# Attention pass of an attention-and-experts kernel, reordered across four engines

**Trace summary.** One profiled execution on the slowest core, in us unless ns is written; L12 is line 12 of the kernel. 1 busy time (PEld: TensorE's weight loads), 2 busy tenths in 40 slices (PEclk: granted clock), 3 DMA queues, 4 the chain that ended last, 5 costly groups with the idle time before them and its releaser, 6 DMA issues.

```text
span 753.7 us, 15450 instructions
## 1 busy us (share of the span) xinstructions
PE 620.4 (82%) x4746; PEld 424.4 (56%) x4746; DVE 512.0 (68%) x1934; ACT 419.9 (56%) x1013; POOL 470.7 (62%) x400
## 2 busy tenths in 40 slices
PE   5899988889987972577899999999999999999200
PEld 3556655565554641355576777777777777777100
DVE  3989898999987661454576666666666666666163
ACT  2543635335353330355687778878778777888200
POOL 3232387888777867254207778787787877888400
PEclk9999998999999885698899999999999999999755
DMA  9836677695774855376647888888887878887799
GB/s 298 298 96 191 181 219 234 196 291 197 224 214 149 263 168 203 107 233 213 195 135 137 137 141 144 141 140 139 141 139 143 139 134 136 145 142 107 140 412 388
DMA packets 121459, 140.40 MB, mean 186 GB/s; under 512 B 22626, under 2 KB 110210, under 8 KB 120834
## 3 DMA queue, kind: packets, MB, share of 16 engines
q1 hardware_dynamic: 88816, 97.29, 43.0%
q0 software_dynamic: 29040, 38.68, 28.7%
q10 hardware_dynamic: 3522, 3.44, 1.6%
HBM read 79.19 MB, written 64.89 MB: 191 GB/s over the span
## 4 chain that ended last, share of the span: by engine, by line
PE 57%; DVE 15%; issue 6%; POOL 6%; ACT 5%; DMA 4%; another core or an unknown queue 4%; SPq 2%; POOLq 0%; ACTq 0%; DVEq 0%
PE psD L1206 13%; PE psK L1173 12%; PE psQ L1173 12%; PE psT L1144 6%; POOL xlist_scratch L580 3%; SPq L511 2%; PE psV L1193 2%; PE psT L1193 2%; DMA W<-acc_scratch 2%; DVE stats L786 2%; DVE W L836 1%; DMA acc_scratch<-arena 1%; PE psK L1222 1%; ACT W L713 1%
## 5 line engine op out<-in xcount | busy, mean ns | idle before, releaser
L641 POOL DMA_INDIRECT acc_scratch<-arena x159 | 248.9, 1566 | 96.4 <-DMA acc_scratch<-arena 48.0
L580 POOL DMA_INDIRECT xlist_scratch<-list_row,dest x128 | 136.8, 1069 | 69.8 <-DMA list_row<-xrow_scratch 36.4
L1013 DVE COPY arena<-psT 128x512 f16<-128x512 f16 x191 | 80.9, 424 | 97.2 <-PE psT L1144 68.4
L1206 PE MATMUL psD<-W,arena 128*128 (+1 forms) x955 | 138.2, 276 | 2.7 <-issue 2.7
L1173 PE MATMUL psQ<-W,arena 128*128 (+1 forms) x570 | 111.8, 334 | 15.9 <-issue 15.1
L1173 PE MATMUL psK<-W,arena 128*128 (+1 forms) x576 | 113.1, 334 | 11.8 <-issue 11.5
L1206 PEld LDWEIGHTS psD<-W,arena 128*128 128x128 f16 x955 | 86.7, 99 | 10.5 <-issue 2.9
L1043 DVE TENSOR_TENSOR arena<-arena 128x64 f16<-128x64 f32 x191 | 42.9, 225 | 59.1 <-ACT arena L672 38.2
L1173 PEld LDWEIGHTS psQ<-W,arena 128*128 128x128 f16 x570 | 51.1, 99 | 51.4 <-issue 18.8
L672 ACT ACTIVATE arena<-arena 128x192 f16<-128x192 f32 x191 | 69.6, 364 | 16.7 <-DVE arena L1037 4.8
L1173 PEld LDWEIGHTS psK<-W,arena 128*128 128x128 f16 x576 | 51.5, 99 | 47.7 <-issue 15.2
(11 more groups left out here) (163 smaller groups left out, 1119.0 us busy)
## 6 DMA issues: line engine op xcount, KB each, us to landing
arena<-xlist_scratch SPq DMA_DIRECT2D x159, 136.0 KB
W<-acc_scratch SPq DMA_DIRECT2D x24, 512.0 KB, 12.4
acc_scratch<-arena SPq DMA_DIRECT2D x16, 512.0 KB, 9.1
arena<-in_L_attn_x_dram SPq DMA_DIRECT2D x10, 512.0 KB, 5.7
arena<-in_L_ffn_down_w_dram SPq DMA_DIRECT2D x23, 192.0 KB
xlist_scratch<-pad_scratch SPq DMA_DIRECT2D x32, 136.0 KB
list_row<-xrow_scratch SPq DMA_DIRECT2D x32, 136.0 KB
acc_scratch<-arena SPq DMA_DIRECT2D x33, 128.0 KB, 11.5
```

What stands on the lines that cost most here:

```text
L580: nc.gpsimd.indirect_dma_start(xlist[:, :], bass.IndirectOffsetOnAxis(ap=dest[:, n:n + 1], axis=0), list_row[j % LISTS][:, :], None).then_ ...
L641: nc.gpsimd.indirect_dma_start(acc[t % ACCS][:, :], bass.IndirectOffsetOnAxis(ap=token[:, (t - NT) % DEEP:(t - NT) % DEEP + 1], axis=0), y ...
L1013: nc.vector.tensor_copy(xT[t % 2].rearrange("p s c t -> p (s c t)"), psX[t % 2]).then_inc(xT_done, 1)
L1206: last = nc.tensor.matmul(psY[u], aT[u][0:height, part], weights(t - 2, GUW + q * H, H, height), start=(n == 0), stop=(n == len(parts) - 1))
```

**Old kernel.**

| what | us |
|---|---|
| median of 3 runs (lowest to highest) | 753.26 (752.37 to 754.77) |
| profiled execution, its own time | 755.46 |
| its span | 753.7 |
| busy in the span: TensorE, VectorE, GpSimd, ScalarE | 620.4, 512.0, 470.7, 419.9 |
| span from 155 to 187: TensorE, VectorE, GpSimd, ScalarE | 28.68, 29.25, 26.43, 14.92 of 32 |

**Task.**

```python
def _decay_scan(x, decay, init):        # s_t = decay * s_{t-1} + x_t
    ...
q, k, v = jnp.split(x @ w_qkv, 3, axis=-1)
q = elu(q) + 1;  k = elu(k) + 1
running_kv = _decay_scan(k * v, decay, init)
running_ksum = _decay_scan(k, decay, init)
den = jnp.clip(jnp.sum(q * running_ksum, axis=-1, keepdims=True), 1e-6, None)
attn = (q * running_kv / den) @ w_out
...
x = x + attention(layernorm(x))
h = layernorm(x)
top_vals, top_idx = jax.lax.top_k(h @ router_w.T + router_b, 4)
rw = softmax(top_vals) * 1.8
x = x + sum_over_experts(rw * (silu(h @ gate.T) * (h @ up.T)) @ down.T) + shared_expert(h)
```

**Patch.** The first LayerNorm's application moves from VectorE to ScalarE, in the form x * rstd + shift; VectorE makes the variance plus epsilon and the negated mean, GpSimd the inverse root and the shift. The K projection of the next sequence's first chunk moves from the start of its step to the middle of the step before, ahead of the turned rows, where eight filler matmuls stood. The attention output is computed ahead of the expert counts, and the counts are made by additions of pairs in place of two reductions, with one running count for each of four row blocks, so that TensorE adds four of them up. The product of the second chunk for the denominator moves from GpSimd to VectorE. The weight copies, the placing of picks and GpSimd's products change their places in the programs.

```diff
# GpSimd
             def root(n, b):
-                pool.wait_ge(ln_aggr[n], TS * b + TS)
-                nc.gpsimd.tensor_tensor(vare[n][:, :], mv[n][:, :, 1], eps[:, :], ALU.add).then_inc(ln_vare[n], 1)
                 pool.wait_ge(ln_vare[n], b + 1)
+                if n == 0 and b >= 1:
+                    pool.wait_ge(xn_ready, TS * b)
                 nc.gpsimd.tensor_tensor(rstd[n][:, :], vare[n][:, :], mhalf[:, :], ALU.pow).then_inc(ln_rstd[n], 1)
+                if n == 0:
+                    pool.wait_ge(ln_less, b + 1)
+                    pool.wait_ge(ln_rstd[0], b + 1)
+                    nc.gpsimd.tensor_tensor(shift, less, rstd[0][:, :], ALU.mult).then_inc(ln_shift, 1)
...
                 if st.before:
                     root(1, b - 1)
-                if st.now:
-                    kv_sum_product(b, 0)
...
                         nc.gpsimd.tensor_tensor(rows[:, part, H:2 * H], xn2[:, part], rows[:, part, 0:H], ALU.subtract).then_inc(split_done, 1)
+                if st.now:
+                    kv_sum_product(b, 0)
                 if b >= 3:
                     list_some(9, 12)
                 if st.now:
-                    k_sum_product(b, 1)
                     kv_sum_product(b, 1)
# ScalarE
+            def norm_in(b):
+                act.wait_ge(ln_shift, b + 1)
+                if b >= 1:
+                    act.wait_ge(xn_transposed, HC * b)
+                for j in range(TS):
+                    nc.scalar.activation(xn[:, j], x_sb[b % 2][:, j], ACT.Identity, bias=shift[:, j:j + 1], scale=rstd[0][:, j:j + 1]).then_inc(xn_ready, 1)
...
+                if st.after:
+                    norm_in(b + 1)
+                if b + 2 < NB:
+                    act.wait_ge(xn_ready, TS * (b + 1))
+                    act.dma_start(x_sb[b % 2], xv[b + 2]).then_inc(x_loaded[b % 2], 16)
                 if st.now:
                     k_parts(b, 1)
...
                     rows_hi(b - 1, 0)
                 if st.now:
-                    prep_out(b, 3)
+                    prep_out(b, 2)
                 if st.before:
                     rows_hi(b - 1, 1)
+                if st.after:
+                    xn_out(b + 1)
                 if st.now:
+                    prep_out(b, 3)
                     prep_out(b, 4)
                     prep_out(b, 5)
-                if st.after:
-                    xn_out(b + 1)
# VectorE
             def norm_stats(n, src, b):
...
+                nc.vector.tensor_scalar(vare[n][:, :], mv[n][:, :, 1], LN_EPS, None, ALU.add).then_inc(ln_vare[n], 1)
+                if n == 0:
+                    nc.vector.tensor_scalar(less, mv[0][:, :, 0], -1.0, None, ALU.mult).then_inc(ln_less, 1)
...
                 if st.past:
                     choose(b - 2)
-                    count_rows(b - 2)
                 if st.before:
                     ...
                         nc.vector.tensor_tensor(attnT[:, c, :], kvsum[c], psD[:, c, :], ALU.mult).then_inc(attn_done, 1)
+                if st.past:
+                    count_rows(b - 2)
                 if st.now:
                     phi(b, 0)
+                    k_sum(b, 0)
                     k_times_v(b, 0)
-                if st.past:
-                    rank_picks(b - 2)
...
                     norm_stats(1, x1_sb, b - 1)
-                if st.after:
-                    dve.wait_ge(xn_transposed, HC * b + HC)
-                    norm(0, xn, x_sb[(b + 1) % 2], b + 1, xn_ready)
-                if st.now:
-                    kv_sum(b, 0)
-                if st.now:
-                    for n in range(3):
+                if st.past:
+                    rank_picks(b - 2)
+                    place(b - 2)
+                if st.now:
+                    for n in range(2):
                         prep_out(b, n)
...
                     norm(1, xn2, x1_sb, b - 1, xn2_ready)
                 if st.now:
+                    kv_sum(b, 0)
+                    prep_out(b, 2)
+                    phi(b, 1)
                     for n in range(3, 6):
                         prep_out(b, n)
-                    phi(b, 1)
+                    k_sum(b, 1)
+                    dve.wait_ge(ksum_done, HC * b + HC)
+                    nc.vector.tensor_tensor(qks[1], qphi[1], ksum[1], ALU.mult).then_inc(qks_made, 1)
                     k_times_v(b, 1)
                     kv_sum(b, 1)
...
-                    v.tensor_reduce(taken[:, :, :], picks_v.rearrange("p j k e -> p j e k"), AX.X, ALU.add).then_inc(taken_done, 1)
-                    dve.wait_ge(taken_done, b + 1)
-                    link(v.tensor_reduce(taken_sum[:, :], taken[:, :, :].rearrange("p j e -> p e j"), AX.X, ALU.add))
-                v.tensor_tensor(seen[(b + 1) % 2][:, :], seen[b % 2][:, :], taken_sum[:, :], ALU.add).then_inc(seen_done, 1)
+                link(v.tensor_tensor(paired, picks_v[:, :, 0:2], picks_v[:, :, 2:K], ALU.add))
+                v.tensor_tensor(taken[:, :, :], paired[:, :, 0], paired[:, :, 1], ALU.add).then_inc(taken_done, 1)
+                dve.wait_ge(taken_done, b + 1)
+                v.tensor_tensor(seen[(b + 1) % 2][:, :, :], seen[b % 2][:, :, :], taken[:, :, :], ALU.add).then_inc(seen_done, 1)
# TensorE
-                if st.now:
-                    pe.wait_ge(xnT_ready, HC * b + HC)
+                if b == 0:
+                    pe.wait_ge(xnT_ready, HC)
                     project(psK, st, 0, 1, k_acted, k_ready)
...
-                if st.past:
-                    rank_rows(b - 2)
                 if st.before:
                     ...                      # projection of the attention output
+                if st.past:
+                    rank_rows(b - 2)
...
                     hold_clock(34)
-                elif st.before:
+                elif st.after:
+                    pe.wait_ge(xnT_ready, HC * (b + 1) + HC)
+                    project(psK, Step(b + 1), 0, 1, k_acted, k_ready)
+                else:
                     pe.wait_ge(x1_done, 2 * b)
                     hold_clock(8, psD[:, 1, :])
```

More of the change, by code:

```diff
@@ L106, in moe_block @@
         rden = carve(TS * HEADS)
+        less = carve(TS)
+        shift = carve(TS)
         carve = carver(arena, ARENA)
@@ L155, in moe_block @@
         carrier = sb("carrier", [P, 1], f32)
-        iota_i = idx8[:, :, :].rearrange("p j k -> p (j k)").bitcast(i32)
+        iota_i = top8[:, :, :].rearrange("p j k -> p (j k)").bitcast(i32)
         iota_e = sb("iota_e", [P, E], f32)
@@ L162, in moe_block @@
         one = sb("one", [P, 1], f32)
-        tiles_i = sb("tiles_i", [P, E], i32)
+        tiles_i = idx8[:, :, :].rearrange("p j k -> p (j k)").bitcast(i32)
         owner = sb("owner", [P, 2], f32)
@@ L168, in moe_block @@
         taken = sb("taken", [P, TS, E], f16)
-        taken_sum = sb("taken_sum", [P, E], f32)
-        seen = [sb(f"seen{n}", [P, E], f16) for n in range(2)]
+        paired = logits[:, :, :].rearrange("p j e -> p (j e)").bitcast(f16).rearrange("p (j k e) -> p j k e", j=TS, k=2)
+        seen = [sb(f"seen{n}", [P, TS, E], f16) for n in range(2)]
         rank = sb("rank", [P, TS * K], f32)
@@ L181, in moe_block @@
         mhalf = sb("mhalf", [P, TS], f32)
-        eps = sb("eps", [P, TS], f32)
         stats = [sb(f"stats{n}", [P, TS, 6], f32) for n in range(2)]
@@ L222, in moe_block @@
         ln_rstd = [sem(f"ln_rstd{n}") for n in range(2)]
+        ln_less, ln_shift = sem("ln_less"), sem("ln_shift")
         xn_ready = sem("xn_ready")
@@ L229, in moe_block @@
         qphi_done, kvsum_done = sem("qphi_done"), sem("kvsum_done")
-        qks_done, qkv_done = sem("qks_done"), sem("qkv_done")
+        qks_done, qks_made, qkv_done = sem("qks_done"), sem("qks_made"), sem("qkv_done")
         den_ready = sem("den_ready")
@@ L529, in _ @@
             nc.gpsimd.memset(mhalf[:, :], -0.5).then_inc(consts_made, 1)
-            nc.gpsimd.memset(eps[:, :], LN_EPS).then_inc(consts_made, 1)
             pool.wait_ge(setup_pool, 2)
@@ L536, in _ @@
                                     base=0, pattern=[[-1, HEADS], [0, D]], channel_multiplier=1).then_inc(consts_made, 1)
-            pool.wait_ge(consts_made, 5)
+            pool.wait_ge(consts_made, 4)
             nc.gpsimd.tensor_copy(ident16[:, :], ident32[:, :]).then_inc(consts_made, 1)
@@ L546, in _ @@
             nc.gpsimd.memset(one[:, :], 1.0).then_inc(route_made, 1)
-            nc.gpsimd.memset(seen[0][:, :], 1.0).then_inc(route_made, 1)
+            nc.gpsimd.memset(seen[0][:, :, :], 1 / TS).then_inc(route_made, 1)
             pool.wait_ge(setup_pool, 5)
@@ L555, in _, with k_sum_product @@
             nc.gpsimd.iota(pad_row[:, ID_AT // 2:ID_AT // 2 + 1].bitcast(i32), [[0, 1]], base=T, channel_multiplier=1).then_inc(pads_made, 1)
[L557 to L560, removed]
+            def k_sum_product(b):
+                pool.wait_ge(qphi_done, HC * b + 1)
+                pool.wait_ge(ksum_done, HC * b + 1)
```

(49 more changed lines are left out.)

**Effect.** The edit cost 5.7% of the run time.

The changed kernel takes 793.78 us (median of 10 runs, 790.90 to 799.19) where the kernel before takes 751.76 us (10 runs): 1.057 times the time, with a 95% interval of 1.053 to 1.061. The change makes the kernel 42.0 us slower.

What follows compares the result with a forecast made beforehand. The prediction took VectorE as the bound of a steady attention step, busy 29.25 of 32 us. It counted about 1.5 us for each of seven steps, 10.5 us, less about 0.5 us for the longer start: 743 us, between 737 and 750.

Steps and rivals of the forecast that it cites:

- a gain of 1.5 us in each of seven steps: Attention pass: about 1.5 us counted of a possible 2.3 us a step, 10.5 us over seven steps.
- The contrary case: Attention pass: K ahead of the turned rows holds up their chain 1.88 us in six steps, about 762 us; slower 0.08.
- VectorE's saving: VectorE, each attention step: normalisation (1.3 us) and reductions (0.8 us saved) go, a product and two tiny operations come; 1.1 us shorter.
- The seam's wait for the denominator: Between two steps: VectorE's 0.91 us wait, with the K projection ahead of the denominator, goes once K is projected earlier.
- GpSimd's busy time: GpSimd, attention step: loses one product of 1.28 us but stays nearly full; a step can hardly fall below 28 us.
- the longer start: Start of the attention pass: the first normalisation waits on more engines, taking about 0.5 us off the gain.

**Why the prediction was wrong.**

The prediction was 743 us, between 737 and 750, by a gain of 1.5 us in each of seven steps. The kernel took 793.78 us.

- **The step that failed: the new order was priced by what it removes and by one seam, the K projection at the border of two steps, and the waits that it makes were put at nothing without a look.** The later place of the pick placement has no term in the sum. The change puts the placing of picks and the share computation behind the second LayerNorm's statistics. SyncE issues the payload store, which needs those shares, ahead of the store of x1, and VectorE's second normalisation overwrites x1 and so waits for that store. In the kernel before the x1 store was issued at 172.02 and the normalisation began at 177.08, with enough other work between. After, x1 was complete at 226.68, its store was issued at 231.27, and VectorE, free at 231.70, stood still until 234.57. That wait is 18.0 us in six steps; in the kernel before there was none for this store.
- **This is the main cause, from both sides.** With SyncE's two stores swapped and nothing else, the changed kernel took 763.39 us: 30 us of the 42 came back. With the placing alone made late in the kernel before, it took 769.32 and 772.11 us instead of 753.10, with 24.4 us of waiting for the store in place of 4.8 us for GpSimd: 18 us from this move alone.
- **The second part is TensorE's clock, which falls twice in a step.** The change took away eight filler matmuls, and the third weight copy now stands behind the normalisation, so TensorE idles through VectorE's wait. In a mid-pass step it did nothing for 4.55 us up to 237.72; its granted clock was 1.00 from 234 to 236 and 0.50 from 236, which is 1.2 of 2.4 GHz. K then took 3.62 us instead of 1.88. The clock was 1.00 from 244 to 246 and fell again in a wait of 1.45 us for ScalarE's copy of the turned rows; the denominator then took 3.42 us instead of 1.85, Q 3.76 instead of 1.96. So the first fall follows VectorE's wait; what brings the second one was not undone alone. The Trainium skill, "TensorE: Matmul & The Clock Gate", Part 1, says that the throttled state is the default and activity releases it; the trace agrees, with 0.50 behind the idle stretch from 236 on and 1.00 from 244 on, once TensorE had been busy.
- **How much the clock carries.** With 24 fillers in the first place and the store left late, K was back at 1.88 us, the denominator and Q in part, and the kernel took 783.63 us, 10 us less. With K put back at the start of its step together with its eight fillers, the mean granted clock of a run was 0.906 to 0.911, close to the 0.917 to 0.922 of the kernel before, and the kernel still took 785.36 us with 18.9 us of waiting for the store: most of the loss doesn't come with the lower clock.
- **The new order is open to such idle time without the store too.** With the stores swapped and the third weight copy put back, TensorE idled 2.27 us ahead of K, its matmuls were slow again (3.14, 3.42 and 3.76 us) without any wait for the store, and the kernel took 783.20 us. So the store's order is what happened here, and the order of work left for TensorE is sensitive to idle time in that place.
- **The contrary case had the wrong reason.** The prediction named K ahead of the turned rows as the way to a slower kernel, at about 762 us (its 1.88 us six times on top of 753.26 makes 764.5). With K put back and its fillers restored, the kernel still took 785.36 us, 8 of the 42 us less. With the stores swapped as well it took 769.20 us, no better than the 763.39 us with K early. Early K is not the main cause, and without the wait for the store it cost nothing that these runs show.
- **VectorE's saving was oversized.** It was put at 1.1 us a step. In a step at full clock of the kernel with the stores swapped VectorE was busy 27.95 us, against 27.98 in a step before: nothing was saved. The removed operations are gone, but the operations that form phi, elu(x) + 1, of K and of Q took 2.7 us each over two steps before, and 3.4 and 4.6 over two steps of the changed kernel. That is 1.3 us a step more, since one pair now runs beside GpSimd's work. That full-clock step took 29.89 us against 30.33 before, so this pair of steps gains 0.4 us, where 1.5 was counted.
- **What was right.** The seam's wait for the denominator, 0.91 us before, was gone in that full-clock step, though VectorE's attention product waited 0.58 us for TensorE's turning instead. GpSimd's busy time fell from 24.77 to 23.04 us.
- **What stays open.** With the stores swapped some 10 us are left. By the starts of the second normalisation, 3.6 us of it arise ahead of the first one, where 0.5 was allowed for the longer start, and 8.0 us in the last interval, 38.3 us against 30.3; the steps between lose about 1 us in all. Of the 12.8 us, 4.3 are regained behind the pass. In the last interval TensorE starts the turned rows 7.2 us behind the normalisation, where it was 3.7, and the denominator 16.8, where it was 11.6, so most of the 8.0 us has arisen by then. With K or the third weight copy put back as well it was still 37.1 and 38.1 us; which move makes it longer was not tried separately.

**What to carry to other kernels.**

When an operation moves, follow what it releases, not only what it waits for: here a small share computation released a small store, and behind it in the same queue stood a large store on which a normalisation in place depended. Put a transfer that an engine will wait for ahead of those that nobody needs soon. And before fillers on TensorE are replaced by useful work, see whether that work can start at the moment when they ran; in this kernel, work that waited for another engine didn't hold the clock.

**What the runs showed of the hardware that was not expected.**

VectorE and GpSimd slow each other when elementwise work on both falls together. The first line is GpSimd's split of the rows in the kernel before; the others are the timeline of the kernel after:

```profile
178.63 2.26 POOL L618 TENSOR_TENSOR arena<-arena 128x512 f16<-128x512 f32 x2 [0.41 <-ACT arena L708]
```

```profile
223.08 0.68 DVE L836 SCALAR_TENSOR_TENSOR W<-W 128x512 f32<-128x512 f32 x1
...
236.12 3.48 POOL L621 TENSOR_TENSOR arena<-arena 128x512 f16<-128x512 f32 x2 [5.01 <-ACT arena L720]
...
238.51 1.64 DVE L836 SCALAR_TENSOR_TENSOR W<-W 128x512 f32<-128x512 f32 x1
...
239.56 1.71 POOL L565 TENSOR_TENSOR W<-W 128x512 f32<-128x512 f32 x1
```

The same VectorE operation on two inputs in SBUF takes 0.68 us while GpSimd only issues list transfers, and 1.64 us beside GpSimd's split of the rows and the product behind it. That split takes 3.48 us for its pair where it took 2.26 in the kernel before, beside operations of VectorE that read PSUM. GpSimd's product takes 1.71 us instead of 1.27. This is read from what overlaps in time; no run moves these operations alone. The Trainium skill, "GPSIMD Engine Reference", section 8, says that GpSimd shares its SBUF interfaces with VectorE and that instructions with two SBUF inputs contend; these rows agree.
